# Edge steps at other places among tiles 9 to 15, and the first two pieces of x loaded whole

## The edit

On TensorE the edge steps move to earlier or other places, and the folding of the counts from step 1 to step 0 (tile 14 for the last). On VectorE the last turn of the weights moves from the iteration of tile 10 to that of tile 9 and the third from 9 to 8; the first 68 columns of pairs are searched in the iteration of tile 9 instead of 10; behind the loop the second search, the slots and the edges found, the turning of the edges' rows and the edges' weights stand at other places among tiles 12 to 14. The first two pieces of x, before halved by partitions over both queues, are loaded whole, one on each queue.

```diff
--- before.py
+++ after.py
@@ -318,9 +318,8 @@
             for a in range(2 * half, 2 * half + 2):
                 load_quarter(queue, t, a)
 
-        def load_x(queue, i, half=None):
-            p = slice(0, P) if half is None else slice(half * P // 2, (half + 1) * P // 2)
-            queue.dma_start(xs[p, i * XG:(i + 1) * XG, :], x_tiles[p, i * XG:(i + 1) * XG, :])\
+        def load_x(queue, i):
+            queue.dma_start(xs[:, i * XG:(i + 1) * XG, :], x_tiles[:, i * XG:(i + 1) * XG, :])\
                 .then_inc(S[f"x_in{i}"], 16)
 
         block = ctx.enter_context(nc.Block())
@@ -335,8 +334,7 @@
             sp.dma_start(pr[:, 0:EW, :], pairs[0:P * EW, :].rearrange("(p c) w -> p c w", p=P))\
                 .then_inc(S["pairs_in"], 16)
             load_half(sp, 0, 0)
-            for i in range(2):
-                load_x(sp, i, 0)
+            load_x(sp, 0)
             load_half(sp, 1, 0)
             for i in range(2, XP, 2):
                 load_x(sp, i)
@@ -465,8 +463,7 @@
         def _(act_e):
             a = nc.scalar
             load_half(act_e, 0, 1)
-            for i in range(2):
-                load_x(act_e, i, 1)
+            load_x(act_e, 1)
             load_half(act_e, 1, 1)
             for i in range(3, XP, 2):
                 load_x(act_e, i)
@@ -475,7 +472,7 @@
             a.activation(warm[:, 0:1], self_col[:, :], ACT.Copy).then_inc(S["g_act_norm_done"], 1)
 
             def high_x(i):
-                act_e.wait_ge(S[f"x_in{i}"], 32 if i < 2 else 16)
+                act_e.wait_ge(S[f"x_in{i}"], 16)
                 a.activation(xh[:, i * XG:(i + 1) * XG, :], xs[:, i * XG:(i + 1) * XG, :], ACT.Copy)\
                     .then_inc(S["xh_done"], 1)
 
@@ -759,20 +756,20 @@
                 first_low(t, C - 1)
 
             PE_HOOKS = {
-                (11, 7): [lambda: edge_slots(0, C1, "f_act1_done", "f_slot1_done")],
-                (12, 2): [first_edges],
-                (13, 2): [lambda: edge_slots(C1, EC + 1, "f_act2_done", "f_slot2_done")],
-                (13, 4): [second_edges],
-                (13, 6): [spread_edges],
-                (14, 3): [lambda: fold_parts(len(BATCH) - 1)],
-                (14, 5): [lambda: edge_heads(0)],
-                (14, 6): [lambda: edge_heads(1)],
+                (10, 7): [lambda: edge_slots(0, C1, "f_act1_done", "f_slot1_done")],
+                (11, 3): [first_edges],
+                (12, 7): [lambda: edge_slots(C1, EC + 1, "f_act2_done", "f_slot2_done")],
+                (13, 1): [second_edges],
+                (13, 3): [spread_edges],
+                (14, 1): [lambda: fold_parts(len(BATCH) - 1)],
+                (14, 3): [lambda: edge_heads(0)],
+                (14, 4): [lambda: edge_heads(1)],
                 (14, 7): [lambda: edge_sums(0, 4)],
                 (15, 0): [lambda: edge_sums(4, 8)],
                 (15, 1): [lambda: edge_sums(8, 12)],
                 (15, 2): [lambda: edge_sums(12, 14)],
-                (15, 4): [over_heads],
-                (15, 6): [edge_rows],
+                (15, 3): [over_heads],
+                (15, 5): [edge_rows],
                 (15, 7): [lambda: edge_sums(14, 15)],
             }
             for t in range(2, T):
@@ -780,7 +777,7 @@
                 for c in range(C):
                     for hook in PE_HOOKS.get((t, c), ()):
                         hook()
-                    if t % OG == 1 and c == 1 and t < T - 1:
+                    if t % OG == 1 and c == 0 and t < T - 1:
                         fold_parts(t // OG)
                     high(t, c)
                     ins = low(t, c)
@@ -1180,37 +1177,37 @@
                 plain_stats(t)
                 transpose_mask(t + TB)
                 plain_scale(t)
-                if t in (5, 6, 9, 10):
-                    turn_weights((5, 6, 9, 10).index(t))
-                if t == T - 6:
+                if t in (5, 6, 8, 9):
+                    turn_weights((5, 6, 8, 9).index(t))
+                if t == T - 7:
                     find_active(0, C1, "adjv1_in", C1, "f_act1_done")
                     make_hots(0, C1, "f_slot1_done", "f_hot1_done")
 
 
             find_active(C1, EC, "adjv2_in", EC2, "f_act2_done")
+            make_hots(C1, EC, "f_slot2_done", "f_hot2_done")
+            slots_found()
             row_scales((T - 4) // OG)
             plain_sums(T - 4)
-            make_hots(C1, EC, "f_slot2_done", "f_hot2_done")
+            edges_found()
             plain_stats(T - 4)
-            slots_found()
             plain_scale(T - 4)
-            edges_found()
             transpose_mask(T - 1)
             compare_edges()
+            for w in range(2):
+                turn_rows(w)
 
             plain_sums(T - 3)
             plain_stats(T - 3)
             plain_scale(T - 3)
             row_scales((T - 2) // OG)
-            for w in range(2):
-                turn_rows(w)
             count_chunks()
-
             scores()
+            row_counts()
+            row_weights()
+
             plain_sums(T - 2)
             plain_stats(T - 2)
-            row_counts()
-            row_weights()
             plain_scale(T - 2)
 
             join_edges()
```

## The computation

```python
q = (x[sub] @ Wq.T + bq).reshape(-1, HEADS, DK)
k = (x[obj] @ Wk.T + bk).reshape(-1, HEADS, DK)
att = ((q * k).sum(-1) / np.sqrt(DK)).T
scores = zeros((HEADS, n, n)).at[:, sub, obj].set(att)
scores = where(adj == 0, -inf, scores).at[:, di, di].set(1e-07)
attn = softmax(scores, axis=2)
out = layernorm(x + (attn.sum(axis=0) / HEADS) @ x)
```

## Baseline

| | us |
|---|---|
| median of 3 runs | 166.91 |
| lowest, highest | 165.83, 167.25 |
| profiled execution, its time | 166.67 |
| profiled execution, its span | 164.9 |
| PE busy | 139.5 |
| DVE busy | 109.4 |
| POOL busy | 83.7 |
| ACT busy | 72.9 |

### Profiler output for the unedited kernel

The page is one execution under the profiler, slowest core; times in us unless marked ns, Lnnn a source line. Parts: engine busy times, 40 slices in busy tenths (PEclk is TensorE's granted clock), DMA queues, the critical chain, the costliest instruction groups (busy, mean ns, idle before and its releaser), DMA issues.

```text
span 164.9 us, 2595 instructions
## 1 busy us (share of the span) xinstructions
PE 139.5 (85%) x850; PEld 63.0 (38%) x850; DVE 109.4 (66%) x337; ACT 72.9 (44%) x174; POOL 83.7 (51%) x89
## 2 busy tenths in 40 slices
PE   6978999699999999999999996799999099994100
PEld 2432334244444444444444442264444055451100
DVE  3487799784598585969687769990579826644500
ACT  0375677527865678267466444616020413210200
POOL 1677787777777777777777777820022020000020
PEclk9999999999999999999999999789999959999555
DMA  5999999999999999999999998103001030001100
GB/s 141 258 291 317 383 322 240 193 204 267 242 197 279 215 219 280 273 235 296 205 201 234 310 259 204 53 4 127 0 4 32 2 129 4 0 4 64 70 16 0
DMA packets 19177, 27.92 MB, mean 169 GB/s; under 512 B 4268, under 2 KB 8748, under 8 KB 19160
## 3 DMA queue, kind: packets, MB, share of 16 engines
q1 hardware_dynamic: 11304, 17.00, 40.5%
q10 hardware_dynamic: 5200, 10.49, 26.4%
q0 software_dynamic: 2656, 0.23, 1.9%
HBM read 23.45 MB, written 4.27 MB: 168 GB/s over the span
## 4 chain that ended last, share of the span: by engine, by line
PE 59%; DVE 18%; DMA 9%; ACT 4%; issue 3%; SPq 2%; ACTq 1%; POOLq 1%; DVEq 0%
PE ps L595 27%; PE ps L601 26%; DMA xs<-in_x_dram 9%; DVE area L1153 3%; PE cps L668 2%; DVE maskT L891 2%; DVE yy L920 2%; ACT xh L479 2%; ACT xl L484 1%; DVE stats L925 1%; DVE wT L1076 1%; SPq L299 1%; PE cps L630 1%; PE eb L649 1%; ACTq L299 1%
## 5 line engine op out<-in xcount | busy, mean ns | idle before, releaser
L399 POOL DMA_INDIRECT adjv<-in_adj_dram,key_i x79 | 79.4, 1005 | 27.5 <-issue 23.8
L595 PE MATMUL ps<-xh,maskT 128*128 128x512 f16 x256 | 76.5, 385 | 2.7 <-DVE maskT L891 1.9
L601 PE MATMUL ps<-xl,maskT 128*128 128x512 f16 x256 | 76.6, 385 | 1.2 <-ACT xl L484 0.7
L492 ACT ACTIVATE mask<-adjf 128x512 f16<-128x512 f32 x58 | 36.8, 646 | 13.9 <-DMA adjf<-in_adj_dram 13.8
L601 PEld LDWEIGHTS ps<-xl,maskT 128*128 128x128 bf16 x256 | 25.0, 99 | 33.2 <-ACT xl L484 2.0
L595 PEld LDWEIGHTS ps<-xh,maskT 128*128 128x128 f16 x256 | 23.4, 99 | 32.1 <-DVE maskT L891 4.7
L891 DVE STREAM_TRANSPOSE maskT<-mask 128x1024 f32<-128x1024 f32 x16 | 19.9, 1243 | 9.9 <-ACT mask L492 9.7
L505 ACT ACTIVATE yb<-yy,shift,rstd 128x512 f32<-128x512 f32 x16 | 13.0, 814 | 17.2 <-DVE shift L932 17.2
L499 ACT ACTIVATE std<-mv 128x1 f32<-128x1 f32 x16 | 3.2, 203 | 30.2 <-DVE mv L927 21.9
L920 DVE SCALAR_TENSOR_TENSOR yy<-xs,kx,ps 128x512 f32<-128x512 f32 x16 | 11.9, 744 | 4.1 <-PE ps L601 3.2
L725 PE MATMUL ps<-calm 128*128 128x512 f16 x48 | 13.4, 439 | 1.2 <-DVE calm L837 1.2
(11 more groups left out here) (160 smaller groups left out, 87.3 us busy)
## 6 DMA issues: line engine op xcount, KB each, us to landing
adjf<-in_adj_dram ACTq DMA_DIRECT2D x32, 256.0 KB, 9.7
adjf<-in_adj_dram SPq DMA_DIRECT2D x32, 256.0 KB, 11.3
out_dram<-yb SPq DMA_DIRECT2D x7, 512.0 KB, 7.7
xs<-in_x_dram ACTq DMA_DIRECT2D x3, 512.0 KB, 15.5
xs<-in_x_dram SPq DMA_DIRECT2D x3, 512.0 KB, 16.3
adjv<-in_adj_dram,key_i POOLq DMA_INDIRECT x79, 4.9
yy<-in_L_gnn_Wq_dram SPq DMA_DIRECT2D x4, 256.0 KB, 10.5
yy<-in_L_gnn_Wk_dram SPq DMA_DIRECT2D x4, 256.0 KB, 15.7
```

The source lines that it names most:

```text
L399: pool.indirect_dma_start(out=out_, out_offset=None, in_=table, in_offset=bass.IndirectOffsetOnAxis(ap=index, axis=0)).then_inc(S[done], 16)
L492: ins = a.activation(by_word(t, q), columns(t, q), ACT.Copy, accum_out=parts[:, t, q:q + 1])
L595: ins = mm(ps[t % PB][:, :], maskT[:, t % TB, c, :, b], xh[:, 2 * c + b, :], start=(c == 0 and b == 0), stop=False)
L601: ins = mm(ps[t % PB][:, :], maskB[:, t % TB, c, :, b], xl[:, 2 * c + b, :], start=False, stop=(c == C - 1 and b == 1))
```

## On the chip

Change in run time: +0.6%.

The changed kernel takes 166.72 us (median of 20 runs), the kernel before 166.10 us in 20 runs beside it. The ratio is 1.006, with a 95% interval of 1.0035 to 1.0085: 0.6 us slower by the medians and 0.6 to 1.4 by the interval, where 3.9 faster was forecast. The ratios here are of the fast runs, those within 1.5% of the fastest of their kernel, and the medians of all. The profiled execution after the change has a span of 165.0 us.

The account below looks back on a forecast made before the run. The prediction took TensorE to bound the kernel from tile 2 on. Its sum was 166.9 - 5.4 (second wait) + 1.6 (first wait) = 163.1 us, most likely 163.0, range 159.0 to 166.8.

Parts of the forecast that it names:

- The second wait: TensorE's 3.72 us wait at the first head projection for turned rows: should go, saving 3.7 plus 1.7 slow clock, about 5.4 us.
- The first wait: TensorE's matmul of the first slots, moved one tile up: wait about 4.2 us instead of 2.49, about 1.6 us worse.
- The pieces of x: Loads of x at the start: same bytes in half the issues, put at 0, half a microsecond either way.
- The way to the other side: 68th gather lands late (wait 5.7, 3.2 worse), projection still waits for the edges' later gather: 170 us; slower overall: 0.09.

## Review

### Why the prediction was wrong

The main cause of the outcome: the first search for set pairs, and with it TensorE's matmul that waits for the search (the first slots), were moved one tile up. TensorE is at the new place at 95 to 97 us, and the search cannot start before 101 to 102, for two reasons that fall together. The 68 gathers that it reads are in at 99.9 to 101.8 us, and VectorE, which now waits about 4 us for the second weight's transfer ahead of the search, comes to it at 100.9 to 101.2. That cost 4.5 us, about what the late moves won (4.4). With the first search over 60 gathers and the second weight turned behind it, TensorE's wait there is 0 and the kernel takes 159.27 us, ratio 0.9599 (0.9527 to 0.967).

**The second wait: held.** The prediction took the wait of 3.72 us at the head projection and the slow clock behind it to go, 5.4 us together. In the changed kernel the wait is 1.10 and the clock stays full: from step (14, 3), where TensorE reaches the projection after the change, to the first sums of the edges took 11.1 us before and takes 6.8 after, a gain of 4.4. The missing microsecond is the 1.1 us that VectorE comes late with the turned rows (131.15 where TensorE was there at 130.60). With the moves from tile 12 on alone the kernel takes 160.49 us, ratio 0.969 (0.9616 to 0.9765), about 5.1 us; part of that is at the first slots, where the earlier counts cut the wait from 2.49 to 1.52 and the clock did not fall.

**The first wait: right in kind, mis-sized, and the failed step of the sum.** The prediction said that the gathers would hold the search and put the landing of the 68th at its issue plus 6.4 us, the median of the landing times of that stretch: in at 98.3 us, counted at 98.9, 1.6 us worse than before (its own figures, 4.2 less 2.49, give 1.7). It had no term for when VectorE comes to the search. In the changed kernel's trace the 68th landed 7.5 us after its issue, at 99.9, and VectorE came at 101.2; the count was there at 101.8. Measured in TensorE's own work the changed kernel stood 4.5 us behind at that point, where 1.6 was forecast. When VectorE was made to stand at the search from 93.6 on, by turning the second weight after it, the gathers let it go at 101.5, 8.86 us after the issue, over the longest (7.8) of the times that the prediction had before it. A wait for 68 gathers ends with the last of them all, and a median is not the price of a last one.

**Not seen at all: the second weight's transfer.** The turn of the second weight moved from tile 9 to tile 8, ahead of its transfer: VectorE waited 4.00 us for it from 89.8 us on. Before, the turn stood at 93.39 and did not wait. In the changed kernel's trace this wait, and not the gathers, came last ahead of the search, by 1.3 us; with the pieces of x halved again the gathers came last, by 0.85. Taking away one of the two is therefore not enough: with the weight turned later alone the kernel took 167.42 us, ratio 1.0089 (1.002 to 1.0159), nothing won; with 60 gathers alone it took 164.75 us (runs from 162.24 to 168.02), still waiting 3.06 us; with both, 159.27.

**The pieces of x: put at nothing, and not nothing.** The prediction gave them 0, within half a microsecond. Loaded whole in the kernel before, and nothing else changed, they cost 1.0 us (ratio 1.0061, 1.0023 to 1.0099). In the changed kernel's trace the first piece was cast at 12.16 us, 10.33 before, TensorE waited 2.6 us for it, 0.8 before, and the third piece was cast at 19.25, 18.61 before. Whether the microsecond is in the changed kernel's total is not shown. With the pieces halved again TensorE came to the first slots 1.6 us earlier and waited 7.19 us instead of 5.00, which speaks against it; the time, 166.47 us, has an interval (0.9957 to 1.0132) too wide to tell.

**The way to the other side** that the prediction named had the gathers land at the late end (3.2 worse) and the projection still waiting. The first half came, and more of it (4.5), though not by the gathers alone; the second did not. In the two traces 4.5 us lost and 4.4 won leave 0.1, as do their spans, 164.9 and 165.0 us. The medians differ by 0.6, and that half microsecond was not traced further.

### What to carry to other kernels

Before a consumer is moved up, work out when its input is there in absolute time, from the producer's pace: here GpSimd issued a gather every 1.25 us from 35 to 100 us in every trace, and the 68th at 91.6 to 92.8, so it did not come sooner when the engines ahead of it did, and what was saved ahead of it was handed back as a longer wait. Take the late end of the landing times for a wait on many transfers, and look at every transfer that a moved step, or a step moved ahead of it, reads, also those for which it did not wait before. Where a fixed time holds a step, ask for less under its semaphore (60 gathers instead of 68) rather than only moving the step, and then look for what holds it next: here it took the later turn of the weight as well.

### What the runs showed of the hardware

The profile's row of a gather is 0.94 us on GpSimd, and with the second weight turned after the search it was 8.86 us from the issue of the 68th until the waiting engine went on, with the transfers of `adj` busy beside it (237 GB/s from 90 to 103 us). In the same trace the gathers issued from 100 us on, when the transfers had fallen to 44 GB/s (102 to 106 us), landed in 2.3 to 3.6. The two gathers of rows in the quiet stretch at 122 us of the kernel before landed in 2.5:

```profile
DMA to landing us min/median/max: 2.5/2.5/2.5
```

That the transfers beside the gathers make the difference fits these numbers; no run changed them alone.

The Trainium skill, in "Perfetto Trace Analysis", section "DMA Instruction — SWDGE (GPSIMD)", says that the profiler's end for such a transfer is when its descriptors are written, not when the data has moved; this case's traces agree, by 0.94 against 8.86 us. The Trainium skill's "DMA: Bandwidth & Descriptors", section "Anatomy of one DMA — SWDGE (gpsimd) path", gives about 2.0 us plus the bytes; the gathers in the quiet stretch (2.5 us) come near it, those beside the transfers of `adj` took up to over four times as long (8.86), and here the measurement decides.

TensorE's clock: after waits of 1.10 and 1.52 us the pairs of matmuls went on at 0.59 us, the upper of the two levels (2.4 GHz). After waits of 2.49, 3.06 and 5.00 us pairs of 1.06 us followed, at once or about a microsecond later: the lower level (1.2 GHz). The granted clock of the stretches that hold them, for TensorE before, after, and with the late moves alone (window, its length, PE busy, clock, DMA share, GB/s):

```profile
106.00:110.00 4.00, 4.00 (x58) 0.69 0.04 6
```

```profile
102.00:106.00 4.00, 4.00 (x15) 0.60 0.90 225
```

```profile
106.00:110.00 4.00, 3.81 (x79) 1.00 0.02 4
```

So the same step's wait, cut by one microsecond in the run with the late moves alone, also gave back the slow stretch behind it.
